# Extra matmuls of TensorE around the turn of y in a two-layer attention kernel

### What does this kernel compute?

```python
# layer 0, cut; x is (8, 512, 128)
dist = arccosh(max(1 + 2 * (|q|^2 + |k|^2 - 2 q k) / denom, 1 + eps)) / sqrt_c
attn = softmax(-dist / sqrt(8))
y    = layernorm(x + (attn @ v) @ Wo.T + bo + x @ Wb.T + bb)
h    = silu(y @ w_gate.T) * (y @ w_up.T)          # 384 hidden features
x    = layernorm(y + h @ w_down.T)
# layer 1: attention over the 8 sequences at each position, then a feed-forward of 512
```

### What does the change do?

A helper issues matmuls of the identity with the projection weights into the bank WIDE: two of 512 columns before the turn of y and one of 256 columns after it. The up rows overwrite that bank next and nothing reads what the extra matmuls wrote. The helper waits for the readers of the bank, the same two waits that the up rows have.

```diff
+            def keep_busy(k, evacuated, widths):
+
+                need(pe, "h_ready", k)
+                need(pe, "qkvb_ev", evacuated)
+                for width in widths:
+                    nc.tensor.matmul(WIDE[:, 0:width], IDF[:], WQKVB[:, 0:width], start=True, stop=True)
+
...
                 if has(-6):
+                    keep_busy(i - 6, evacuated, (512, 512))
                     turn_y1(i - 6)
+                    keep_busy(i - 6, evacuated, (256,))
                     ffn_up(i - 6, evacuated)
                     ffn_gate(i - 6)
```

### What does the profiler show before the change?

How to read it: one execution, slowest core, us unless ns; L and a number is a source line. 1 busy time by engine, 2 the same in 40 slices (tenths; PEclk the granted TensorE clock), 3 DMA queues, 4 the chain that set the end, 5 groups by cost and what they waited for, 6 DMA issues and landing times. The chain is left out here.

```text
span 1671.3 us, 13101 instructions
## 1 busy us (share of the span) xinstructions
PE 1082.6 (65%) x3638; PEld 472.4 (28%) x3638; DVE 1293.2 (77%) x2234; ACT 1149.3 (69%) x876; POOL 460.4 (28%) x460
## 2 busy tenths in 40 slices
PE   2345555667657656766676566565218988889797
PEld 1011112222223222222222222223114453454544
DVE  5987788899889898889989878834776858878611
ACT  1589999899899899899989999972103333233221
POOL 3223223214114113213312311101543524524400
PEclk8566577667666766776766767676658989999999
DMA  1788998898898978987988899670000000000000
GB/s 43 174 183 173 186 182 175 173 187 163 175 187 179 182 163 178 194 164 165 190 175 171 174 188 180 133 172 0 0 0 0 1 0 13 0 13 0 0 13 13
DMA packets 120902, 194.97 MB, mean 117 GB/s; under 512 B 75616, under 2 KB 86624, under 8 KB 104416
## 3 DMA queue, kind: packets, MB, share of 16 engines
q0 software_dynamic: 18432, 134.23, 40.1%
q1 hardware_dynamic: 102368, 59.56, 15.9%
HBM read 40.39 MB, written 2.36 MB: 26 GB/s over the span
## 5 line engine op out<-in xcount | busy, mean ns | idle before, releaser
L1379 DVE SCALAR_TENSOR_TENSOR u<-scores,u 128x1024 f32<-128x1024 f32 x256 | 301.3, 1219 | 60.3 <-PE scores L463 57.8
L475 PE MATMUL bc_pv<-w,v_group 128*9 128x512 f32 x1024 | 253.9, 677 | 44.5 <-ACT w L830 44.5
L463 PE MATMUL scores<-op_qk 64*128 64x512 bf16 x512 | 185.7, 482 | 109.4 <-DVE u L1379 99.2
L830 ACT ACTIVATE w<-w,curvature_sb 128x2048 f32<-128x2048 f32 x128 | 245.8, 1991 | 0.4
L1360 DVE TENSOR_SCALAR u<-recip_q_bc,recip_k 128x512 f32<-128x512 f32 x512 | 217.7, 488 | 34.1 <-DMA v<-u 33.4
L824 ACT ACTIVATE w<-v 128x2048 f32<-128x2048 f32 x128 | 235.1, 1900 | 3.0 <-DMA v<-u 2.7
L699 PE MATMUL scores<-u,qk_rows 128*128 128x512 f32 x512 | 221.6, 595 | 0.0
L1092 POOL DMA_DIRECT2D v<-u x128 | 113.3, 888 | 368.9 <-ACT u L805 271.4
L1388 DVE SCALAR_TENSOR_TENSOR v<-u 128x2048 f32<-128x2048 f32 x64 | 149.4, 2338 | 0.3 <-issue 0.3
L808 ACT ACTIVATE v<-v 128x2048 f32<-128x2048 f32 x64 | 120.5, 1900 | 20.4 <-DVE v L1388 20.3
L699 PEld LDWEIGHTS scores<-u,qk_rows 128*128 128x128 f32 x512 | 98.0, 192 | 124.2 <-issue 122.7
(11 more groups left out here) (268 smaller groups left out, 1863.6 us busy)
## 6 DMA issues: line engine op xcount, KB each, us to landing
v<-u POOLq DMA_DIRECT2D x128, 1024.0 KB, 10.5
recip_q_bc<-recip_q_rows SPq DMA_DIRECT2D x128, 256.0 KB, 3.6
op_qk<-qk_rows SPq DMA_TRANSPOSE x128, 3.8
qk_rows<-in_h SPq DMA_DIRECT2D x2, 1024.0 KB
out_x<-x_res SPq DMA_DIRECT2D x8, 256.0 KB, 2.4
x_in<-in_x SPq DMA_DIRECT2D x24, 64.0 KB, 3.2
qk_rows<-in_w SPq DMA_DIRECT2D x3, 256.0 KB
u<-in_x SPq DMA_DIRECT2D x8, 64.0 KB, 2.1
```

The source lines that it names most:

```text
L463: ins = nc.tensor.matmul(SC[half][:, c, :], operands(n, p)[64 * e:64 * e + 64, 1, kt * P:(kt + 1) * P], operands(n, p)[64 * e:64 * e + 64, ...
L475: ins = nc.tensor.matmul(BCPV[32 * j:32 * j + HD + 1, :], VG[:, kt, j, :], W[:, j, kt * SEQ:(kt + 1) * SEQ], start=(kt == 0), stop=(kt == ...
L830: nc.scalar.activation(W[:, j, :], W[:, j, :], ACT.Exp, scale=NEGS2 if j in TWO_ROOTS else NEGS).then_inc(S["e_done"], 1)
L1379: nc.vector.scalar_tensor_tensor(u, SC[half][:].rearrange("p a b -> p (a b)"), 0.0, u, ALU.max, ALU.mult).then_inc(S["u_done"], 1)
```

### What were the times without the change?

| | before |
|---|---|
| median of 3 runs | 1672.51 us (1668.58 to 1673.36) |
| profiled execution, own time | 1673.53 us |
| its span | 1671.3 us |
| VectorE, ScalarE, TensorE busy | 77%, 69%, 65% |
| mean granted TensorE clock | 0.732 of full speed |
| VectorE's passes L1379, idle before them | 60.3 us, 57.8 us of it ended by TensorE's scores |

### Did it help?

Run time went down by 1.6%.

| | before | after |
|---|---|---|
| median | 1672.93 us (1668.58 to 1674.04, 4 runs) | 1646.22 us (1642.98 to 1646.43, 4 runs) |
| ratio, 95% interval | | 0.9841 (0.9819 to 0.9862) |
| profiled execution's span | 1671.3 us | 1643.8 us |
| mean granted TensorE clock | 0.732 | 0.775 |
| TensorE busy | 1082.6 us | 1141.3 us |

The kernel became 26.7 us faster, although TensorE is busy 59 us longer. The forecast was 1655 us, within 1634 to 1672.

The account below looks back on a forecast made before the run. The prediction took layer 0's ring of ScalarE, VectorE and TensorE as the bound. Full-clock weighings (19 us) and their earlier start (13 us) made a 32 us ceiling; keeping 18 us gave 1655 us, range 1634 to 1672.

Parts of the forecast that it names:

- its mechanism: Layer 0: extra matmuls hide in TensorE's idle time and raise its clock earlier in many groups; 18 us gained, 0.74 faster.
- The step that missed a cost: Before the turn of y: wide matmuls take about 1.8 us at half clock, hide in 2.65 us idle; turn no later.
- The step that was too small: Layer 0's gain: a ceiling of about 32 us, of which a little over half, 18 us, is kept.
- the ceiling: Layer 0: full-clock weighings and their earlier start give at most about 32 us, within the 48.0 us of held table loads.
- weighings at full clock: All 1024 weighing passes: mean 0.248 us falls to 0.229 us at full clock, returning 19 us.
- their earlier start: First weighing, after faster up and gate rows: exponentials allow a start only 0.48 us sooner, 13 us over 28 groups.
- the two idle gaps: TensorE's remaining gaps around the turn: with VectorE's work and transfers they keep part of the 32 us, leaving 18 us.
- the transfers: Layer 0: with the remaining gaps and VectorE's own work, they keep part of the 32 us; no separate size given.
- The other side: First weighing at half clock, 7.3 us; in every third group, 22 us lost, 1695 us; chance of slower 0.08.

### Why was the prediction right in its mechanism and small in its size?

**The main cause, shown.** The extra matmuls bring TensorE's clock to full speed earlier in each group of layer 0, and the first weighing of the values, which releases ScalarE's next table load and VectorE's next scores, ends earlier. The idle time of ScalarE ahead of that table load fell from 48.0 to 15.6 us and the kernel took 1646.2 us instead of 1672.9. With the same matmuls only 8 columns wide, the time was 1675.9 us beside 1675.3 before, and the clock rose in mid-weighing as before: it is the clock. With half of the first weighing left out and no extra matmul, the time was 1644.6 us at a clock no higher than before: that is the path. The traces agree over all 27 groups in which a weighing follows the turn of y. From the moment at which y is finished to the end of the first weighing they took 9.88 us on average before, 9.93 us with the 8-column matmuls and 8.27 us with the change; the first weighing ran wholly at full clock in 1, 1 and 24 of them.

The Trainium skill, page "TensorE: Matmul & The Clock Gate", Part 1, says that "the default state is throttled, and activity releases the throttle". The trace agrees: the granted clock stood at 0.50 when the extra matmuls began and at 1.00 behind them. The 8-column ones left it at 0.50 up to the weighing.

**The step that missed a cost.** The prediction priced the two wide matmuls at 1.8 us at half clock, so that they fit into TensorE's 2.65 us of idle time and the turn starts no later. They took 3.36 us in one group, in which the clock rose at their end, and up to 3.78 us in others. In that group the turn started at 649.67 us with y finished at 649.18 (648.83 + 0.35), 0.49 us behind it; in others it was up to 0.91 us behind it, and in the kernel before 0.06 us. The price came from the wrong row: the weighing's passes cost 0.229 us each at full clock although one lasts 677 ns on average, so they overlap. The rows of the same shape stood in the trace before, the projection of x by the same weights:

```profile
448.45 2.08 PE L446 MATMUL wide<-w_qkvb_sb,x_t 128*128 128x512 f32 x2
...
654.58 1.12 PE L446 MATMUL wide<-w_qkvb_sb,x_t 128*128 128x512 f32 x2 [1.28 <-DVE x_t L1259]
```

Two passes took 2.08 us at half clock, as in most of these rows, and 1.12 us at full clock; four of them at half clock couldn't fit into 2.65 us. By the page "FP8 and Floating Point Precision" of the Trainium skill, section TensorE Precision Notes, a true fp32 matmul makes four passes through the array. As an estimate from that, four times 512 columns at 1.2 GHz are 1.71 us for one matmul; the trace is near it, with 3.78 / 2 = 1.89 us where the clock was 0.50 throughout.

The late turn cost nothing visible where the weighing still waited for exponentials after the up and gate rows (0.88 us in that group). Where TensorE makes scores between the gate rows and the weighing, nothing waited there, and a turn up to 0.91 us late moved the weighing back with it. The step was wrong, and its cost was smaller than what the clock gave.

**The step that was too small.** The prediction put the ceiling at 32 us: 19 us from weighings at full clock and 13 us from their earlier start. It then kept a little over half, 18 us, for fear of the two idle gaps and the other engines. The measured gain was 26.7 us. Two parts of this can be read:

- The fear of the gaps was too large. Of the first weighings that the timeline shows by themselves, none of 19 ran its 16 passes in 3.6 us before, and 17 of 19 did after. All weighings lost 13.6 us of busy time (253.9 to 240.3), of the 19 us.
- The earlier start was worth more than the 13 us. In six groups, about every fourth, TensorE makes scores between the gate rows and the weighing, and in five of these up, gate and scores all ran at half clock before the change. One such group of the kernel before, and one of the kernel after:

```profile
696.60 0.48 PE L505 MATMUL small<-ident_f,y 128*128 128x128 f32 x1 [2.65 <-DVE y L1430]
...
701.24 1.89 PE L463 MATMUL scores<-op_qk 64*128 64x512 bf16 x4
703.05 7.60 PE L475 MATMUL bc_pv<-w,v_group 128*9 128x512 f32 x32
...
709.04 1.28 ACT L824 ACT_TABLE_LOAD   x1 [4.07 <-PE bc_pv L475]
```

```profile
678.31 3.78 PE L512 MATMUL wide<-w_qkvb_sb,ident_f 128*128 128x512 f32 x4
681.88 0.42 PE L505 MATMUL small<-ident_f,y 128*128 128x128 f32 x1
...
684.63 1.06 PE L463 MATMUL scores<-op_qk 64*128 64x512 bf16 x4
685.61 7.08 PE L475 MATMUL bc_pv<-w,v_group 128*9 128x512 f32 x32
...
689.42 1.28 ACT L833 ACT_TABLE_LOAD   x1
```

There the weighing begins 3.73 us after the turn instead of 6.45 us. With the later turn taken in, it begins 4.6 us after y is finished instead of 6.5 us, 1.9 us sooner; the prediction counted 0.48 us for every group. This is where most of the gain lies: five such groups held the table load 20.1 of the 48.0 us before (4.07 us in the one shown) and 0.1 us after, so 20.0 of the 32.4 us by which that wait fell come from five of 28 groups.

**What gave part of it back.** The prediction named the transfers, and they did take some: the logarithms behind the table load waited 4.8 us more for transfers of v (2.7 to 7.5 us). When half of the first weighing was left out, they waited 8.3 us more than before (11.0 us). So the next limit on this path lies there, and a still shorter weighing is worth less.

**The other side.** The prediction's way to a slower kernel was a clock that rises too soon, falls in the gaps and leaves the weighing at half clock. In 17 of those 19 groups the weighing ran at full clock. In the other two it did happen: the clock rose before the up rows, was back at 0.50 in the gate rows, and the weighing took 4.60 and 4.38 us, less than the 7.3 us that the prediction feared.

**Which part of the change did it.** The two wide matmuls alone gave 24.7 us (1650.6 us), the short one alone also 24.7 us (1650.6 us), both together 26.7 us. The intervals of the three ratios overlap (0.9844 to 0.9888, 0.9839 to 0.988, 0.9819 to 0.9862), so whether the second part adds anything is not settled. Each part makes the rise earlier: of the 27 groups the first weighing ran wholly at full clock in 20 with the wide two alone and in 14 with the short one alone, and it ended 8.56 and 8.93 us after y was finished (9.88 us before, 8.27 us with both). The time doesn't follow these in proportion. With both parts the weighing already waited for exponentials (0.88 us in one group), so a still faster TensorE gains nothing there; why the two alone come out alike was not tested further.

### What carries over to other kernels?

Where TensorE comes out of idle time at half clock into work that other engines wait for, extra matmuls in its idle gaps can pay even though nobody reads them; look at the granted clock in fine slices around the waited-for instruction first. Price such a filler by a row of the same shape and type, not by a stream whose passes overlap. Start with the smallest filler: here one matmul of 256 columns a group brought almost what five times as many columns brought.

### What did the runs show of the hardware that was not expected?

More recorded busy time of TensorE did not go with a higher clock. The 8-column matmuls were busy 40.0 us over the run and the mean granted clock was 0.734, as before (0.732); the single 256-column matmul a group was busy 29.7 us, the mean was 0.742, and the kernel was 24.7 us faster. Even these means hardly differ: what counted was when within the group the clock rose (wholly full clock in the first weighing of 1 of 27 groups with the 8-column matmuls, of 14 with the single short one), and a mean over the run doesn't show that.
